# Two-layer graph network on one core: the row sums' half copied before the relu, three low parts taken before the fold, neighbouring row sums in halves, small layer-norm and degree operations moved to GpSimd, and 16 more native column blocks

## The chip, the cores and the metric

The kernel runs on one core of one Trainium2 chip. The metric is the time of one execution on the device in microseconds (us), the median of several runs. Engines go by short names: PE is TensorE (PEld its weight loads), DVE is VectorE, ACT is ScalarE, POOL is GpSimd, SP is SyncE, whose queue only issues loads here.

## The reference

`x` is 10000 x 128, `adj` is 10000 x 10000 in float32 and is used by both layers:

```
h  = relu(layernorm(x))
x1 = x + relu(adj @ (items @ Wi.T + bi) + (h @ Wu.T + bu))
h2 = relu(layernorm(x1))
d  = (adj + I).sum(axis=1) ** -0.5          # 0 where infinite
s  = h2 @ Wo.T + bo
out = x1 + d[:, None] * ((adj + I) @ (d[:, None] * s))
```

The second layer needs row sums of the whole of `adj`, and features `s` that exist only for rows whose first layer is finished.

## The kernel before

**Tiling.** The rows of `adj` are cut into 20 blocks b of 512 (the last has 272), the columns into 20 blocks g of 512. A block of 512 x 512 is loaded as two units of 128 partitions x 1024 elements (512 KB): unit u holds two chunks of 128 columns of `adj`, each with the block's 512 rows along the free axis. There are 40 units to a row block; unit 39 has one chunk of 16 rows.

**Products.** PE multiplies at float32 accuracy in one of two ways. A *split* unit is rounded by ACT into a high part (`round_up`, L426), and DVE or POOL subtracts that from the raw unit to give the low part (`take_low`, L614 on DVE, L330 on POOL); then each chunk takes three matmuls, high with `h_high`, high with `h_low` (L754), and low with `h_high` (L761). A *native* unit is multiplied as float32 straight from the raw buffer (L745) and needs neither part. `NATIVES[b]` says how many column blocks g are native in row block b (47 in all), `NATIVE_ORDER` which ones; their whole features lie in parts of `s_high` and `s_low` that are not yet used.

**Two passes.** The first pass goes over all 20 row blocks. For each unit it adds the first layer's product into PSUM bank z1 and, where the column block's second features exist already (g < min(b, 16), "known"), the second layer's product into z2, with three more matmuls a chunk. It also adds every unit to the row sums `acc`, 128 x 1024 in PSUM (`row_sum`, L626 for the first unit, L629 for the others; on DVE). The second pass loads the remaining column blocks again and does only the second layer.

**Who takes the low parts.** In blocks b < 14 (`SHARED`) POOL takes those of the odd units and DVE those of the even ones; from b = 14 DVE takes all. A POOL low part also waits for the low part of the split unit before it.

**Buffers.** Raw units lie in 7 buffers. SP loads unit t when unit t - 7 has been added to the row sums and its low part is taken (or its native product done). High and low parts lie in rings of 4: the high part of split unit n waits for PE's use of n - 4, and so does the low part.

**Order.** Each engine's program is written out by hand: a loop over the 40 units k of a block, with the small work of the block before put at fixed k. At the boundary between blocks:

- ACT, at k = 3 (after the high parts of units 0 to 2): `take_z(b-1)`, which waits for the end of z1 and applies relu and bias (`r_t`, L443), waits for z2 and copies it (`part`, L449), and then waits for all 40 row sums and copies half of `acc` to `fold` (L451).
- DVE, at k = 0: the low part of unit 0 if it is one of DVE's, then `fold_sums(b-1)` (L618), which adds the other half of `acc` to `fold` after ACT's copy; then unit 0 overwrites `acc`.
- PE starts a block only when `r_t` of the block before is made; at k = 2 it multiplies `fold` with ones (L784, the degrees).

**Small work, by k:** DVE does layer-norm statistics of x at k = 3 (`ln_start`, L547 to L556), `shift_u` = -mean * rstd at 7 (`ln_shift`, L561), degrees at 10 (L566, L571), the first residual and its statistics at 14 (L585, L547), `d_sb` at 16 (`scales`, L576) and the second `shift` at 19 (L561). POOL raises to the power -1/2 (`power`, L321) at k = 4, 11 and 15, each ahead of its next low part.

## Time and profile before

| | |
|---|---|
| time before, median of 3 runs | 2405.06 us (2404.99 to 2415.74) |
| the profiled execution's own time | 2403.12 us |
| its span | 2401.3 us |
| granted clock of TensorE, mean | 0.992 |

The span is cut here at the starts of ACT's relu (L443), one for each row block: block 0 runs from 34.1 to 105.7 us, blocks 1 to 9 from there to 844.9, 10 to 13 to 1214.8, 14 to 18 to 1734.1, block 19 to 1796.3, and the second pass from there to 2401.3. Line numbers are those of the kernel before. In a row, "out<-in" names the tile written and those read; a clock of 1.00 is the engine's full 2.4 GHz.

### The profile page before, as it was taken

The numbers are of one execution on the slowest core, as the hardware profiler recorded it, in microseconds if no ns is written. First come the engines' busy times: TensorE is split into PE (matmuls) and PEld (weight loads), VectorE is DVE, ScalarE is ACT, GpSimd is POOL, SyncE is SP. The second block draws the span as 40 slices with busy tenths as digits, with TensorE's granted clock in tenths as the row PEclk, the third lists the DMA queues.
The fourth block names the chain that finished last, engine by engine and source line by source line (L and its number), as shares of the span: only waits on it lengthen the run. The fifth ranks groups of instructions, "written<-read, shape, count | busy, mean of one in ns | idle before, by whom it ended". The sixth has DMA issues, their size and how long they took to land.

```text
span 2401.3 us, 30379 instructions
## 1 busy us (share of the span) xinstructions
PE 2314.5 (96%) x10126; PEld 1803.3 (75%) x10126; DVE 2185.6 (91%) x2480; ACT 1325.1 (55%) x1517; POOL 661.1 (28%) x351
## 2 busy tenths in 40 slices
PE   7999999989999999999999999999999999999998
PEld 5555666667777777777877778787797788888877
DVE  7899998999999988998899999898898999999998
ACT  3334444545555555555545444444457777777775
POOL 1234444554655555554510000000001000000001
PEclk8999999999999999999999999999999999999999
DMA  8888888777777777776756656565579999999997
GB/s 284 308 292 280 268 278 275 253 258 255 257 247 254 252 237 241 243 236 215 244 201 210 226 195 220 197 215 201 171 228 348 403 397 398 382 394 394 387 395 298
DMA packets 193426, 662.67 MB, mean 276 GB/s; under 512 B 22562, under 2 KB 23122, under 8 KB 193268
## 3 DMA queue, kind: packets, MB, share of 16 engines
q1 hardware_dynamic: 174944, 620.45, 73.4%
q10 hardware_dynamic: 13396, 24.27, 2.8%
q0 software_dynamic: 4928, 16.01, 1.8%
q8 instruction: 80, 1.31, 0.2%
q14 instruction: 78, 0.64, 0.1%
HBM read 641.74 MB, written 16.01 MB: 274 GB/s over the span
## 4 chain that ended last, share of the span: by engine, by line
PE 68%; DVE 16%; issue 11%; POOL 3%; DMA 2%; ACT 1%; DVEq 0%; SPq 0%; POOLq 0%; ACTq 0%
PE z L754 42%; PE z L761 22%; DVE acc L629 10%; POOL adj_low L330 2%; DVE adj_low L614 2%; PE z L745 2%; DMA adj<-in_adj_main 1%; DVE acc L626 1%; DVE fold L618 1%; PE ps_s L805 1%; PE ps_r L776 0%; DVE stats L547 0%; DMA s_high<-x_in 0%; DVE stats_u L547 0%; PE z L831 0%
## 5 line engine op out<-in xcount | busy, mean ns | idle before, releaser
L426 ACT ACTIVATE adj_high<-adj 128x1024 fp32r<-128x1024 f32 (+1 forms) x1138 | 1161.4, 1028 | 948.1 <-PE z L754 595.5
L614 DVE TENSOR_TENSOR adj_low<-adj,adj_high 128x1024 fp32r<-128x1024 f32 (+3 forms) x919 | 1082.1, 1187 | 80.7 <-ACT adj_high L426 54.3
L629 DVE TENSOR_TENSOR acc<-acc,adj 128x1024 f32<-128x1024 f32 (+1 forms) x780 | 926.7, 1188 | 27.6 <-DVE acc L629 0.9
L754 PE MATMUL z<-adj_high,h_high 128*128 128x512 f32 (+1 forms) x1692 | 685.4, 406 | 0.0
L330 POOL TENSOR_TENSOR adj_low<-adj,adj_high 128x1024 fp32r<-128x1024 f32 x219 | 527.2, 2407 | 534.5 <-DVE adj_low L614 404.2
L754 PE MATMUL z<-adj_high,h_low 128*128 128x512 f32 (+1 forms) x1692 | 650.0, 385 | 0.0
L761 PE MATMUL z<-adj_low,h_high 128*128 128x512 f32 (+1 forms) x1692 | 529.2, 392 | 63.6 <-POOL adj_low L330 34.6
L754 PE MATMUL z<-adj_high,s_high 128*128 128x512 f32 (+1 forms) x1280 | 496.4, 389 | 1.9 <-ACT adj_high L426 1.9
L754 PE MATMUL z<-adj_high,s_low 128*128 128x512 f32 (+1 forms) x1280 | 492.9, 386 | 0.0
L761 PEld LDWEIGHTS z<-adj_low,h_high 128*128 128x128 f32 x1692 | 306.6, 188 | 165.0 <-POOL adj_low L330 59.5
L761 PE MATMUL z<-adj_low,s_high 128*128 128x512 f32 (+1 forms) x1280 | 390.6, 386 | 0.7 <-DVE adj_low L614 0.3
L754 PEld LDWEIGHTS z<-adj_high,h_high 128*128 128x128 f32 x1692 | 318.9, 188 | 89.8 <-issue 26.4
L754 PEld LDWEIGHTS z<-adj_high,h_low 128*128 128x128 f32 x1692 | 318.9, 188 | 68.2 <-issue 12.0
L754 PEld LDWEIGHTS z<-adj_high,s_high 128*128 128x128 f32 x1280 | 241.5, 189 | 56.3 <-issue 5.8
L761 PEld LDWEIGHTS z<-adj_low,s_high 128*128 128x128 f32 x1280 | 238.8, 189 | 51.9 <-DVE adj_low L614 3.9
L754 PEld LDWEIGHTS z<-adj_high,s_low 128*128 128x128 f32 x1280 | 241.7, 189 | 47.6
L321 POOL TENSOR_TENSOR rstd_u<-var_u,minus_half 128x4 f32<-128x4 f32 x20 | 25.2, 1259 | 427.0 <-DVE var_u L556 425.6
L745 PE MATMUL z<-adj,s_high 128*128 128x512 f32 x200 | 92.7, 606 | 7.4 <-DMA s_high<-x 7.4
L618 DVE TENSOR_TENSOR fold<-acc,fold 128x512 f32<-128x512 f32 (+1 forms) x20 | 13.6, 679 | 81.6 <-ACT fold L451 81.6
L745 PE MATMUL z<-adj,s_low 128*128 128x512 f32 x176 | 79.4, 593 | 0.8 <-ACT r_t L443 0.8
L321 POOL TENSOR_TENSOR dpow<-deg,minus_half 128x4 f32<-128x4 f32 x20 | 36.9, 1844 | 140.5 <-DVE deg L571 140.5
L745 PEld LDWEIGHTS z<-adj,s_high 128*128 128x128 f32 x200 | 38.5, 194 | 48.0 <-issue 46.4
(89 smaller groups left out, 800.5 us busy)
## 6 DMA issues: line engine op xcount, KB each, us to landing
adj<-in_adj_main SPq DMA_DIRECT2D x1146, 512.0 KB, 4.7
adj<-in_adj_rest SPq DMA_DIRECT2D x46, 272.0 KB, 3.0
x_in<-in_x ACTq DMA_DIRECT2D x40, 256.0 KB, 4.2
adj<-in_item_t SPq DMA_DIRECT2D x10, 512.0 KB, 7.2
x_dram<-x ACTq DMA_DIRECT2D x20, 256.0 KB, 3.7
out_dram<-normed POOLq DMA_DIRECT2D x19, 256.0 KB, 5.0
part_dram<-part ACTq DMA_DIRECT2D x18, 256.0 KB, 2.0
x<-x_dram POOLq DMA_DIRECT2D x10, 256.0 KB, 6.3
```

The costliest lines, as they stand in the source:

```text
L321: pool.tensor_tensor(dst[:, :], src[:, :], minus_half[:, :], ALU.pow).then_inc(S[signal], 1)
L330: pool.tensor_tensor(low(t), raw(t), high(t).bitcast(F32), ALU.subtract).then_inc(pool_lows, 1)
L426: act.activation(high(t), raw(t), ACT.Copy).then_inc(highs_made, 1)
L614: dve.tensor_tensor(low(t), raw(t), high(t).bitcast(F32), ALU.subtract).then_inc(lows_made, 1)
L618: dve.tensor_tensor(fold[:, 0:width(e)], acc[:, 0:width(e)], fold[:, 0:width(e)], ALU.add).then_inc(S["fold_made"], 1)
L626: dve.tensor_copy(acc[:, 0:t.cols], raw(t)).then_inc(row_sums, 1)
L629: dve.tensor_tensor(acc[0:t.rows, 0:t.cols], acc[0:t.rows, 0:t.cols], raw(t), ALU.add).then_inc(row_sums, 1)
L745: last = pe.matmul(z[:, 0:w], chunk(whole_of(t.g), j % CHUNKS)[0:t.rows, :], raw(t)[:, i * w:(i + 1) * w], start=starts and i == 0, stop=e ...
L754: last = pe.matmul(z[:, 0:w], chunk(features[k], first + i)[0:t.rows, :], high(t)[:, i * w:(i + 1) * w], start=starts and i == 0 and k == ...
L761: last = pe.matmul(z[:, 0:w], chunk(features[0], first + i)[0:t.rows, :], low(t)[:, i * w:(i + 1) * w], start=False, stop=ends and i == le ...
L805: last = pe.matmul(ps_s[0:rows, c * F:(c + 1) * F], turned[:, c * P:c * P + rows], wo[:, :], start=True, stop=True)
```

## The change

Five edits in one.

1. Sixteen more column blocks are native: 63 instead of 47, one or two more in each of row blocks 0 to 9.
2. ACT's copy of half of the row sums becomes a function of its own, `half_of_sums`, still at k = 3 but ahead of `take_z`.
3. At k = 0 DVE takes the low parts of its own units among 0, 1 and 2 before `fold_sums`.
4. A row sum with another row sum right before or behind it is issued as two instructions of 512 columns, each waiting only for its own half; the semaphore `row_sums` counts 2 for a unit.
5. `shift` and `d_sb` are made by POOL, right behind the power that they need; DVE makes `minus` = -mean beside the variance. DVE's stages at k = 7, 16 and 19 are gone.

```diff
--- before.py
+++ after.py
@@ -24,9 +24,10 @@
 RAW = 7
 RING = 4
 HELD = 16
-NATIVES = [11, 10, 8, 6, 5, 4, 2, 1, 0, 0, 0, 0, 0, 0, 0, 0, 0, 0, 0, 0]
+AHEAD = 3
+NATIVES = [12, 11, 9, 8, 7, 6, 4, 3, 2, 1, 0, 0, 0, 0, 0, 0, 0, 0, 0, 0]
 SHARED = 14
-NATIVE_ORDER = list(range(18, 7, -1))
+NATIVE_ORDER = list(range(18, 6, -1))
 BACK = (21, 25, 29)
 SCRATCH = 1024
 LN_EPS = 1e-5
@@ -147,9 +148,28 @@
 
 PLAN = all_units()
 SPLITS = [t for t in PLAN if t.split]
+
+
+def by_vector(t):
+
+    return t.split and not t.pool
+
+
+def halved():
+
+    out = set()
+    for units in FIRST_PASS:
+        low_first = [k >= AHEAD and by_vector(t) for k, t in enumerate(units)] + [True]
+        for k in range(1, UNITS):
+            if len(units[k].parts) == 2 and not (low_first[k] and low_first[k + 1]):
+                out.add(units[k].at)
+    return out
+
+
 FIRST_PASS = [[t for t in PLAN if t.phase == 1 and t.b == b] for b in range(BLOCKS)]
 SECOND_PASS = [[t for t in PLAN if t.phase == 2 and t.b == b] for b in range(BLOCKS)]
 SUMMED = sum(t.phase == 1 for t in PLAN)
+HALVED = halved()
 
 
 def gnn_two_layers(nc, x, adj_main, adj_edge, adj_rest, adj_corner, item_t, w_item_t, b_item4, w_user_t, b_user,
@@ -204,6 +224,7 @@
         stats = {k: sb(f"stats_{k}", [P, CHUNKS, 6]) for k in "u2"}
         shift = {k: sb(f"shift_{k}", [P, CHUNKS]) for k in "u2"}
         mv = {k: sb(f"mv_{k}", [P, CHUNKS, 2]) for k in "u2"}
+        minus = {k: sb(f"minus_{k}", [P, CHUNKS]) for k in "u2"}
         var = {k: sb(f"var_{k}", [P, CHUNKS]) for k in "u2"}
         rstd = {k: sb(f"rstd_{k}", [P, CHUNKS]) for k in "u2"}
         d_sb = sb("d_sb", [P, BLOCKS * CHUNKS])
@@ -239,8 +260,8 @@
         zeros_made = sem("zeros_made")
         part_in = [sem(f"part_in{i}") for i in range(2)]
         x1_in = [sem(f"x1_in{i}") for i in range(2)]
-        STAGES = ("u_stats", "u_aggr", "u_var", "u_rstd", "u_shift", "u_norm", "u_turned", "u_relu", "u_added",
-                  "z1_summed", "r_relu", "r_turned", "x1_made", "l2_stats", "l2_aggr", "l2_var",
+        STAGES = ("u_stats", "u_aggr", "u_minus", "u_var", "u_rstd", "u_shift", "u_norm", "u_turned", "u_relu", "u_added",
+                  "z1_summed", "r_relu", "r_turned", "x1_made", "l2_stats", "l2_aggr", "l2_minus", "l2_var",
                   "l2_rstd", "l2_shift", "h2_norm", "h2_turned", "h2_relu", "sup_mm", "sup_bias", "s_scaled",
                   "s_high", "s_made", "acc_half", "fold_made", "deg_mm", "deg_zero", "deg_safe", "deg_pow", "d_made",
                   "part_made", "zt_made", "zt_turned", "out_made", "back_high", "back_low")
@@ -297,7 +318,7 @@
                 else:
                     before = PLAN[t.at - RAW]
                     if before.phase == 1:
-                        sp.wait_ge(row_sums, before.at + 1)
+                        sp.wait_ge(row_sums, 2 * before.at + 2)
                     if before.split:
                         wait_low(sp, before)
                     else:
@@ -329,24 +350,32 @@
                     pool.wait_ge(lows_made, before.m + 1)
                 pool.tensor_tensor(low(t), raw(t), high(t).bitcast(F32), ALU.subtract).then_inc(pool_lows, 1)
 
+            def shifts(key, prefix, k):
+                power(rstd[key], var[key], prefix + "_var", prefix + "_rstd", k)
+                pool.wait_ge(S[prefix + "_minus"], done(k))
+                pool.wait_ge(S[prefix + "_rstd"], done(k))
+                pool.tensor_tensor(shift[key][:, :], minus[key][:, :], rstd[key][:, :], ALU.mult).then_inc(
+                    S[prefix + "_shift"], 1)
+
             def degree_power(e):
-                if e:
-                    pool.wait_ge(S["d_made"], done(e - 1))
                 power(dpow, deg1, "deg_safe", "deg_pow", e)
+                pool.wait_ge(S["deg_pow"], done(e))
+                pool.tensor_tensor(d_sb[:, e * CHUNKS:(e + 1) * CHUNKS], dpow[:, :], deg0[:, :],
+                                   ALU.subtract).then_inc(S["d_made"], 1)
 
             for b in range(BLOCKS):
                 for k, t in enumerate(FIRST_PASS[b]):
                     if k == 4:
-                        power(rstd["u"], var["u"], "u_var", "u_rstd", b)
+                        shifts("u", "u", b)
                     if b:
                         if k == 11:
                             degree_power(b - 1)
                         if k == 15:
-                            power(rstd["2"], var["2"], "l2_var", "l2_rstd", b - 1)
+                            shifts("2", "l2", b - 1)
                     if t.pool:
                         take_low(t)
             degree_power(LAST)
-            power(rstd["2"], var["2"], "l2_var", "l2_rstd", LAST)
+            shifts("2", "l2", LAST)
 
             pool.wait_ge(S["fold_made"], done(LAST))
             pool.wait_ge(S["deg_mm"], done(LAST))
@@ -433,6 +462,12 @@
                 act.wait_ge(S["h2_turned"], done(e))
                 act.activation(turned[:, 0:width(e)], ps_t[:, 0:width(e)], ACT.Relu).then_inc(S["h2_relu"], 1)
 
+            def half_of_sums(e):
+                act.wait_ge(row_sums, 2 * UNITS * (e + 1))
+                if e:
+                    act.wait_ge(S["deg_mm"], done(e - 1))
+                act.activation(fold[:, 0:width(e)], acc[:, width(e):2 * width(e)], ACT.Copy).then_inc(S["acc_half"], 1)
+
             def take_z(e):
                 if e:
                     act.wait_ge(S["z1_summed"], e)
@@ -447,8 +482,6 @@
                     if e > 1:
                         act.wait_ge(S["part_stored"], landed(e - 1))
                     act.activation(part[:, 0:width(e)], z2[:, 0:width(e)], ACT.Copy).then_inc(S["part_made"], 1)
-                act.wait_ge(row_sums, UNITS * (e + 1))
-                act.activation(fold[:, 0:width(e)], acc[:, width(e):2 * width(e)], ACT.Copy).then_inc(S["acc_half"], 1)
                 if e:
                     act.wait_ge(S["part_made"], e)
                     act.dma_start(part_dram[e][:, 0:width(e)], part[:, 0:width(e)]).then_inc(S["part_stored"], 16)
@@ -456,6 +489,7 @@
             for b in range(BLOCKS):
                 for k, t in enumerate(FIRST_PASS[b]):
                     if k == 3 and b:
+                        half_of_sums(b - 1)
                         take_z(b - 1)
                     if k == 11:
                         if b >= 2:
@@ -493,6 +527,7 @@
                 for k, t in enumerate(SECOND_PASS[b]):
                     if b == 0:
                         if k == 3:
+                            half_of_sums(LAST)
                             take_z(LAST)
                             act.wait_ge(S["u_norm"], done(LAST))
                             act.dma_start(x_in[:, :], x[LAST]).then_inc(S["xr_in"], 16)
@@ -552,29 +587,21 @@
                 last.then_inc(S[prefix + "_aggr"], 1)
                 dve.wait_ge(S[prefix + "_aggr"], done(k))
                 if k:
-                    dve.wait_ge(S[prefix + "_rstd"], done(k - 1))
+                    dve.wait_ge(S[prefix + "_shift"], done(k - 1))
+                dve.tensor_scalar(minus[key][:, :], mv[key][:, :, 0], -1.0, None, ALU.mult).then_inc(
+                    S[prefix + "_minus"], 1)
                 dve.tensor_scalar(var[key][:, :], mv[key][:, :, 1], LN_EPS, None, ALU.add).then_inc(
                     S[prefix + "_var"], 1)
 
-            def ln_shift(key, prefix, k):
-                dve.wait_ge(S[prefix + "_rstd"], done(k))
-                dve.scalar_tensor_tensor(out=shift[key][:, :], in0=mv[key][:, :, 0], scalar=-1.0, in1=rstd[key][:, :],
-                                         op0=ALU.mult, op1=ALU.mult).then_inc(S[prefix + "_shift"], 1)
-
             def degrees(e):
                 dve.wait_ge(S["deg_mm"], done(e))
+                if e:
+                    dve.wait_ge(S["d_made"], done(e - 1))
                 dve.tensor_scalar(deg0[:, :], ps_d[:, 0:CHUNKS], 1.0, 0.0, ALU.add, ALU.is_equal).then_inc(
                     S["deg_zero"], 1)
                 dve.wait_ge(S["deg_zero"], done(e))
-                if e:
-                    dve.wait_ge(S["deg_pow"], done(e - 1))
                 dve.scalar_tensor_tensor(out=deg1[:, :], in0=ps_d[:, 0:CHUNKS], scalar=1.0, in1=deg0[:, :],
                                          op0=ALU.add, op1=ALU.add).then_inc(S["deg_safe"], 1)
-
-            def scales(e):
-                dve.wait_ge(S["deg_pow"], done(e))
-                dve.tensor_tensor(d_sb[:, e * CHUNKS:(e + 1) * CHUNKS], dpow[:, :], deg0[:, :],
-                                  ALU.subtract).then_inc(S["d_made"], 1)
 
             def first_residual(e):
                 dve.wait_ge(S["r_turned"], done(e))
@@ -623,36 +650,40 @@
                 if k == 0:
                     if t.b:
                         dve.wait_ge(S["fold_made"], done(t.b - 1))
-                    dve.tensor_copy(acc[:, 0:t.cols], raw(t)).then_inc(row_sums, 1)
-                else:
-                    dve.wait_ge(row_sums, t.at)
-                    dve.tensor_tensor(acc[0:t.rows, 0:t.cols], acc[0:t.rows, 0:t.cols], raw(t), ALU.add).then_inc(
-                        row_sums, 1)
+                    dve.tensor_copy(acc[:, 0:t.cols], raw(t)).then_inc(row_sums, 2)
+                    return
+                if t.at in HALVED:
+                    for i in range(2):
+                        at = slice(i * width(t.b), (i + 1) * width(t.b))
+                        dve.wait_ge(row_sums, 2 * t.at - 1 + i)
+                        dve.tensor_tensor(acc[:, at], acc[:, at], raw(t)[:, at], ALU.add).then_inc(row_sums, 1)
+                    return
+                dve.wait_ge(row_sums, 2 * t.at)
+                dve.tensor_tensor(acc[0:t.rows, 0:t.cols], acc[0:t.rows, 0:t.cols], raw(t), ALU.add).then_inc(
+                    row_sums, 2)
 
             for b in range(BLOCKS):
                 for k, t in enumerate(FIRST_PASS[b]):
                     if k == 3:
                         dve.wait_ge(S["xu_in"], landed(b + 1))
                         ln_start(x_in, "u", "u", b)
-                    if k == 7:
-                        ln_shift("u", "u", b)
                     if b:
                         if k == 10:
                             degrees(b - 1)
                         if k == 14:
                             first_residual(b - 1)
-                        if k == 16:
-                            scales(b - 1)
-                        if k == 19:
-                            ln_shift("2", "l2", b - 1)
                         if k == 32:
                             support_bias(b - 1)
                         if k == 37:
                             second_features(b - 1)
-                    if t.split and not t.pool:
+                    if k == 0:
+                        for ahead in FIRST_PASS[b][:AHEAD]:
+                            if by_vector(ahead):
+                                take_low(ahead)
+                        if b:
+                            fold_sums(b - 1)
+                    if by_vector(t) and k >= AHEAD:
                         take_low(t)
-                    if k == 0 and b:
-                        fold_sums(b - 1)
                     row_sum(t, k)
 
             def take_sum(t):
@@ -694,10 +725,6 @@
                             degrees(LAST)
                         if k == 13:
                             first_residual(LAST)
-                        if k == 16:
-                            scales(LAST)
-                        if k == 18:
-                            ln_shift("2", "l2", LAST)
                         if k == 32:
                             support_bias(LAST)
                         if k == 36:
```

## Rows read from the trace of the kernel before

**Rows 1.** The page: busy time of each engine over the span.
```profile
PE 2314.5 (96%) x10126; PEld 1803.3 (75%) x10126; DVE 2185.6 (91%) x2480; ACT 1325.1 (55%) x1517; POOL 661.1 (28%) x351
```

**Rows 2.** Windows: stretch, length, busy (instructions) of PE PEld DVE ACT POOL, clock, DMA, GB/s.
```profile
105.70:844.90 739.20, 694.71 (x2795) 498.14 (x2796) 687.90 (x793) 367.43 (x452) 367.79 (x163) 1.00 0.79 264
844.90:1214.80 369.90, 364.10 (x1621) 292.77 (x1620) 334.59 (x368) 197.05 (x233) 201.31 (x88) 1.00 0.70 234
1214.80:1734.10 519.30, 508.10 (x2260) 414.32 (x2259) 481.76 (x553) 244.95 (x288) 28.55 (x15) 0.99 0.60 206
1796.30:2401.30 605.00, 594.55 (x2635) 478.70 (x2634) 538.17 (x554) 447.03 (x444) 38.32 (x65) 1.00 0.98 379
...
417.20:499.60 82.40, 77.93 (x313) 55.21 (x312) 76.63 (x88) 40.82 (x51) 40.73 (x18) 1.00 0.77 255
...
844.90:933.90 89.00, 87.34 (x388) 69.70 (x387) 81.86 (x92) 49.32 (x59) 50.44 (x23) 1.00 0.73 244
```

**Rows 3.** Chain of waits in block 5: start, us, eight split matmuls.
```profile
459.25 1.83 PE z L754 x8
```

**Rows 4.** Timeline in block 5: a native column block and what follows it.
```profile
418.43 3.59 PE L745 MATMUL z<-adj,s_low 128*128 128x512 f32 x8
...
421.86 0.95 PE L784 MATMUL ps_d<-ones_col,fold 128*128 128x1 f32 x8
```

**Rows 5.** Waits in blocks 1 to 9: who <- released by, us in total, times, longest.
```profile
PEld z L761 <- POOL adj_low L330: 50.4, 50, 2.0
...
DVE fold L618 <- ACT fold L451: 29.2, 9, 4.8
PEld z L761 <- DVE adj_low L614: 24.9, 29, 1.6
```

**Rows 6.** Waits over the whole span.
```profile
DVE fold L618 <- ACT fold L451: 81.6, 20, 6.6
...
ACT r_t L443 <- PE z L761: 21.6, 17, 3.6
```

**Rows 7.** Timeline around the boundary from block 15 to block 16.
```profile
1524.08 0.69 ACT L443 ACTIVATE r_t<-z,bu 128x512 f32<-128x512 f32 x1 [1.16 <-PE z L761]
...
1526.56 0.69 DVE L618 TENSOR_TENSOR fold<-acc,fold 128x512 f32<-128x512 f32 x1 [5.41 <-ACT fold L451]
...
1528.49 1.22 DVE L614 TENSOR_TENSOR adj_low<-adj,adj_high 128x1024 fp32r<-128x1024 f32 x1
1529.63 1.23 DVE L629 TENSOR_TENSOR acc<-acc,adj 128x1024 f32<-128x1024 f32 x1
1529.77 0.73 PE L761 MATMUL z<-adj_low,h_high 128*128 128x512 f32 x2 [2.09 <-DVE adj_low L614]
```

**Rows 8.** Groups by line and shape: count, busy us, mean ns, idle before.
```profile
L330 POOL TENSOR_TENSOR adj_low<-adj,adj_high 128x1024 fp32r<-128x1024 f32 x219 | 527.2, 2407 | 534.5 <-DVE adj_low L614 404.2 <-ACT adj_high L426 112.6 <-PE z L761 17.7
L585 DVE TENSOR_TENSOR x<-ps_r,x_in 128x512 f32<-128x512 f32 x19 | 12.9, 681 | 0.0
```

**Rows 9.** Small operations by line: duration in ns, min/median/max.
```profile
L561 DVE SCALAR_TENSOR_TENSOR shift_u<-mv_u,rstd_u x20: 152/1529/1543, 49.1 to 1746.7; 128x4 f32<-128x4 f32 x20
...
L556 DVE TENSOR_SCALAR var<-mv x20: 170/170/171, 133.8 to 1814.3; 128x4 f32<-128x4 f32 x20
```

**Rows 10.** Timeline in block 5, where the second layer norm starts.
```profile
450.28 1.23 DVE L614 TENSOR_TENSOR adj_low<-adj,adj_high 128x1024 fp32r<-128x1024 f32 x1
450.45 1.92 POOL L321 TENSOR_TENSOR rstd<-var,minus_half 128x4 f32<-128x4 f32 x1 [2.11 <-DVE var L556]
...
451.43 2.56 DVE L629 TENSOR_TENSOR acc<-acc,adj 128x1024 f32<-128x1024 f32 x2
452.35 2.39 POOL L330 TENSOR_TENSOR adj_low<-adj,adj_high 128x1024 fp32r<-128x1024 f32 x1
...
453.90 0.86 DVE L576 TENSOR_TENSOR d_sb<-dpow,deg 128x4 f32<-128x4 f32 x1
...
454.79 0.74 PE L761 MATMUL z<-adj_low,h_high 128*128 128x512 f32 x2 [0.22 <-POOL adj_low L330]
```

## The prediction

> **What bounds the kernel now.** I read the page first. PE is busy 96% of the span and DVE 91% [rows 1]; neither share says which one sets the time, so the windows come next, one for each kind of stretch.
>
> The second pass takes 605.00 us with the DMA engines busy 98% of it, against 60 to 79% in the stretches before [rows 2]. The change touches nothing in it but the first block's boundary, so I take it as fixed. Everything is decided in the 1700 us of row blocks 0 to 18.
>
> There the question is how far PE is from its own pace. Eight split matmuls take 1.83 us of the chain, 0.228 us each [rows 3]; a native column block starts at 418.43 and what follows it at 421.86, 3.43 us later [rows 4]. A fresh split column block is 4 chunks x 3 matmuls x 0.228 = 2.74 us, a known one (both layers) twice that, 5.47 us, a native one 3.43 us. The block's other matmuls, transposes and short last unit I put at 3.3 us net: block 10 below leaves no room for much more. From the kernel's own counts:
>
> - blocks 1 to 9 hold 45 known, 36 native and 99 fresh column blocks: 246.2 + 123.5 + 270.8 + 29.7 = 670.1 us of pace, in 739.2 us [rows 2]: 69.1 us lost, 7.7 a block.
> - blocks 10 to 13 hold 46 known and 34 fresh: 357.8 us of pace in 369.9: 12.1 us lost, 3.0 a block. Block 10 alone: 85.3 in 89.0, 3.7 lost.
> - blocks 14 to 18 hold 77 known and 23 fresh: 500.6 in 519.3: 18.7 us lost, 3.7 a block.
>
> So PE's pace is the floor, and about 100 us lie above it. The waits say where from: in blocks 1 to 9 PE's weight loads wait 50.4 us for POOL's low parts and 24.9 us for DVE's [rows 5], which together is the loss. There DVE is busy 687.9 us and idle 29.2 us more for the fold [rows 2, 5], 717 of 739: it is late because it is full. In blocks 10 to 13 it is busy 334.6 of 370 [rows 2], and the loss is under half. From block 14 DVE is busy 481.8 of 519.3 [rows 2], and its idle time is again the fold's: 81.6 us over 20 boundaries [rows 6]. One boundary shows what that does. DVE stands still 5.41 us, from 1521.15, until ACT's copy is there, which stands behind relu and `part`; then come fold, copy, and only at 1528.49 unit 1's low part, for which PE waited 2.09 us [rows 7]. ACT has made the high parts of units 0 to 2 by 1522.92, where its idle time begins.
>
> **The change, part by part.**
>
> *Native blocks.* Each of 16 costs PE 3.43 - 2.74 = 0.69 us more: +11.1 us of pace (10.4 of it in blocks 1 to 9, 0.7 in block 0). Each takes one DVE low part (1.2 us) and one POOL low part (2.4 us) away, and two of ACT's high parts, which are not near any limit. Nothing hides the 11.1 us, since PE's pace is the floor.
>
> *Small operations.* `shift` takes DVE 1.53 us at the median and 0.152 at least [rows 9]; `d_sb` takes 0.86 us in block 5 and ends at 454.76, with POOL's low part (454.74) [rows 10]. So the long ones start inside a POOL low part and cannot run beside it. For blocks below 14 DVE loses up to 1.53 + 1.53 + 0.86 = 3.9 us and gains two `minus`, like `var` 0.17 each [rows 9]: -3.5 us a block. From block 14 POOL is idle and the same edit is worth +-0.1 us. POOL gains three small multiplications or subtractions a block. No row shows one; the bounds are 0.15 us (the same on DVE) and the power's 1.92 us [rows 10], which there includes waiting for DVE's low part to end at 451.51; I take 0.9 us each. Behind the power stands POOL's next low part, and behind that PE: at 452.35 and 454.79 [rows 10]. If PE has no slack there, each of three a block delays it by the whole of it; over 13 blocks that is 39 places, 0 to 75 us. In most blocks I expect DVE, and POOL with it, to be ahead of PE by then, so I count these inside the loss that stays.
>
> The Trainium skill (GPSIMD Engine Reference, Key points) says that GpSimd shares its SBUF interfaces with VectorE and contends with DVE instructions that have two SBUF inputs or run in a 2-port mode. The trace agrees for `shift` (1.53 against 0.152 us), and by the rule the edit moves the collision to POOL's new operations against DVE's low parts and does not abolish it; the sum would be the same as above, with more weight on the upper bound of the three places.
>
> *Halves.* Two row sums in a row start 2.56 - 1.23 = 1.33 us apart [rows 10], a row sum behind a low part 1.14 us [rows 7]: the wait for the sum before costs 0.19 us. A 128x512 operation of DVE from PSUM takes 0.681 us [rows 8]; if halves overlap as the independent pair does (by 1.23 - 1.14 = 0.09), a sum in two halves takes 2 x 0.59 = 1.18. In a low-sum-sum pattern this is 2.36 for 1.14 + 1.33 = 2.47, -0.1 us a pair; among native units -0.15 a unit. With nearly all of 38 units in each of blocks 0 to 13 halved (about 530 in all) DVE gets some 2 to 3 us a block. The other bound is that halves do not overlap: 2 x 0.68 + 0.2 = 1.56, +0.2 a sum, +8 us a block. I take the first, as `low` and `sum` do overlap [rows 7].
>
> *Boundary.* ACT idles 1.16 us before relu [rows 7] and 21.6 us over 17 boundaries [rows 6], so a copy of 0.59 us ahead of relu is mostly free; in the 3 others ACT was late already and PE gets relu 0.6 us later, and in some of blocks 2 to 8 the row sums end about as relu starts: +1 us in all, 6 at most. DVE then takes the low parts of units 1 and 2 in its idle time, folds at about 1524 instead of 1526.56, and unit 1 stops no one. The 2.1 us go, and with them, I expect, the dip of the clock behind such a wait (0.99 over blocks 14 to 18, 1.00 in the two stretches before [rows 2]). Row sums 0 to 2 come after three low parts, but no later than now, so their buffers and SP's loads are not late.
>
> *What stays.* In blocks 1 to 9 DVE falls by 3.5 + 1.2 to 2.4 + 2 + the fold's 3 us. In block 5: 76.6 busy [rows 2] becomes about 70, against a pace of 74.5 + 1.4 = 75.9. That is more slack than block 10 has now (81.9 busy, pace 85.3), and block 10 loses 3.7 us. So I let blocks 1 to 9 keep 3.8 us each, 34 of the 69.1: -35 us. Blocks 10 to 13 keep 8 of 12.1 (the boundary goes, the stalls behind the second layer norm stay): -4. Blocks 14 to 18 keep 1.2 each of 18.7: -12.7. Block 19, with the same boundary (the longest idle time is 6.6 us [rows 6]): -2.5.
>
> Sum: +11.1 - 35 - 4 - 12.7 - 2.5 + 1 = -42 us. The rows come from an execution of 2403.12 us (span 2401.3), 1.9 below the median shown, 2405.06; from the median the forecast is 2363 us.
>
> **The rivals.**
>
> *A, half of it.* POOL's small work holds PE at the three places. At 0.7 us each, 27 us of the gain go: 2390. For it: PE waits for POOL low parts twice as long as for DVE's [rows 5], and block 10 to 13 have the same stalls although DVE has slack. Against: POOL idles 534 us before its low parts [rows 8].
>
> *B, halves are a pure loss.* If two halves cost DVE 1.56 us, blocks 0 to 13 get 8 us of DVE work instead of losing 2.5. In block 5 DVE is then at 80, above the pace of 75.9, and the block ends near 82, as before; blocks 1 to 9 gain nothing and 10 to 13 nothing: 2405 - 12.7 - 2.5 + 0.7 + 1 = 2391, and about half way from 2363 if halves cost 2 x 0.68 = 1.36. The Trainium skill (VectorE: DVE Perf Modes, the TRN2 errata) says that SBUF latency is exposed between instructions, so that many small tiles pay per tile what a large one pays once; by that rule halves lose, and the rows show its size, 2 x 0.681 - 1.23 = 0.13 us, less than the 0.19 of the dependence.
>
> *C, slower.* Blocks 1 to 13: every shift and `d_sb` on POOL meets DVE's low part, is held up to 1.2 us, and PE sees all of it. The gain of 42 us is gone at 42 / 39 = 1.1 us a place; at 1.5 us the time is 2363 + 58 = 2421. For it: the power on POOL took 1.92 us and ended 0.86 us after DVE's low part, and PE waited behind it [rows 10]. Against: DVE leads by more when it has less to do.
>
> *D, the natives take what the rest gives:* the stalls are a pattern of handing over, not of DVE's load, and blocks 1 to 9 keep 6.5 us each: -10.6 instead of -35, 2387.
>
> **How the numbers follow.** The forecast 0.58, A 0.12, B 0.12, D 0.11, C 0.07. Below the forecast the bound is PE's pace with 1.5 us lost in every block: 21 more us in blocks 1 to 9, 2 in 10 to 13 and 2 behind them, 2338. The range reaches from there to just past A and B, 2338 to 2392. About 0.5%, 12 us, is what a measurement of this kernel can tell from no change: faster means below 2393. The forecast, most of A, B and D lie there: 0.83; within 0.5% 0.11 (the rest of A, B, D, the mild end of C); slower 0.06.
>
> **What would show it.** L618's idle time falls from 81.6 us to under 25, and its start moves ahead of relu's end. PEld's waits for low parts in blocks 1 to 9 fall from 75 to about 35. Block 5 ends in about 79.7 us, block 16 in about 103 instead of 105.8. The second pass stays at 605. Pairs of halves start about 0.59 us apart: near 0.78 is B. POOL's multiplications are near 0.9 us: 2 us and PE waits behind them are C. The prediction is wrong if PE's waits for POOL do not fall, or if blocks 0 to 9 lose more than the natives' 11 us allow.

## The result, and the profile after

The changed kernel takes 2326.16 us (median of 4 runs, 2322.66 to 2329.96) against 2405.96: ratio 0.966, interval [0.963, 0.969]. The forecast was 2363 us, with 2338 to 2392 as its range. The direction was right; the gain of about 80 us is nearly twice the 42 us forecast, and the time lies below the range.

The page after has PE busy 99% of a span of 2323.0 us, and the chain that ended last now runs over PE for 90% of it, where it was 68%, with DVE 16%, before. The windows, cut at the relus as before, are those of blocks 1 to 9, 10 to 13, 14 to 18, the second pass, block 5 and block 10:

```profile
107.50:797.20 689.70, 684.81 (x2735) 491.44 (x2735) 657.55 (x1101) 336.42 (x423) 338.84 (x175) 1.00 0.83 283
797.20:1157.70 360.50, 360.14 (x1622) 293.62 (x1621) 340.05 (x515) 196.63 (x233) 208.57 (x100) 1.00 0.73 240
1157.70:1658.80 501.10, 501.10 (x2260) 411.52 (x2259) 482.92 (x560) 244.24 (x288) 31.02 (x30) 1.00 0.65 213
...
1717.10:2323.00 605.90, 595.16 (x2635) 480.29 (x2633) 537.17 (x553) 445.95 (x444) 39.28 (x67) 0.99 0.98 379
393.80:470.00 76.20, 76.20 (x304) 54.50 (x303) 73.47 (x123) 36.63 (x47) 37.37 (x19) 1.00 0.83 285
797.20:883.50 86.30, 86.13 (x388) 69.95 (x387) 83.26 (x129) 49.34 (x59) 52.02 (x26) 1.00 0.77 250
```

Against [rows 2]: blocks 1 to 9 take 49.5 us less, 10 to 13 9.4, 14 to 18 18.2, block 19 3.9 (58.3 after 62.2), the second pass 0.9 more, and what lies before the first cut 1.8 more. Blocks 14 to 18 take 501.1 us where PE's pace, by the prediction's count, is 500.6, and PE is busy in all of it: next to nothing is left to gain there without changing PE's work. In blocks 1 to 9 the pace rose to 680.5 by the native blocks, so 9.2 us lie above it; before, 69.1 us lay above 670.1.

The one row of PE's weight loads waiting for a low part in blocks 1 to 9 after (who <- released by, us, times, longest), to be held against the 50.4 and 24.9 us of [rows 5]:

```profile
PEld z L788 <- POOL adj_low L351: 5.3, 5, 1.6
```

No row of PE waiting for DVE's low part is left there, and over the whole span the fold waits 0.9 us, in two places, where it waited 81.6 us [rows 6]. DVE still stands, but elsewhere: its waits for ACT's high parts grew from 54.3 to 104.6 us over the span. It now stands because it is ahead, and PE doesn't wait for it.

The boundary from block 15 to 16, timeline of ACT and DVE with one of PE's (start, us, instruction), as in [rows 7]:

```profile
1450.98 2.35 DVE L641 TENSOR_TENSOR adj_low<-adj,adj_high 128x1024 fp32r<-128x1024 f32 x2
...
1453.87 0.58 ACT L469 ACTIVATE fold<-acc 128x512 f32<-128x512 f32 x1
1454.00 1.23 DVE L641 TENSOR_TENSOR adj_low<-adj,adj_high 128x1024 fp32r<-128x1024 f32 x1 [0.67 <-ACT adj_high L455]
...
1455.13 0.69 ACT L478 ACTIVATE r_t<-z,bu 128x512 f32<-128x512 f32 x1 [0.67 <-PE z L788]
1455.14 0.68 DVE L645 TENSOR_TENSOR fold<-acc,fold 128x512 f32<-128x512 f32 x1
...
1458.55 0.62 PE L788 MATMUL z<-adj_low,h_high 128*128 128x512 f32 x2
```

The copy ends at 1454.45 and relu still starts when z1 is ready; DVE folds at 1455.14, beside the relu and not 2.5 us behind its start as in [rows 7] (1526.56 against 1524.08); PE takes unit 1's low part at 1458.55 without a wait, where it had waited 2.09 us.

TensorE's clock has a part in this. In the trace before, PE ran at the full clock for about 2 us behind that wait of 2.09 us; then the granted clock fell to the lower of its two levels, 1.2 instead of 2.4 GHz. The window of that stretch of the kernel before (columns as in [rows 2]):

```profile
1531.90:1535.60 3.70, 3.70 (x11) 2.86 (x10) 3.63 (x13) 1.06 (x1) 1.01 (x1) 0.54 0.79 258
```

Matmuls that follow each other in 0.23 us elsewhere take 0.43 us there. Over blocks 14 to 18 the clock is 0.99 before and 1.00 after. Of the 18.2 us by which these blocks got shorter, 11.2 were time in which PE was not busy (519.3 - 508.10), and 7.0 lay in its busy time (508.10 - 501.10); about 5 of these 7 are the clock, by an estimate from 1% of 519.3 us.

### The profile page after: what moved, and what is told of

It is laid out like the page before. It is cut to its first block, busy times and chain, and to the rows that moved or that the text cites. A ratio compares the mean times of both kernels' runs of the same rounds, so it can differ in the third digit from the quotient of the medians.

```text
span 2323.0 us, 30735 instructions
## 1 busy us (share of the span) xinstructions
PE 2293.0 (99%) x10062; PEld 1794.2 (77%) x10062; DVE 2160.0 (93%) x2974; ACT 1288.8 (55%) x1485; POOL 642.6 (28%) x395
## 4 chain that ended last, share of the span: by engine, by line
PE 90%; DVE 4%; DMA 2%; issue 2%; POOL 1%; ACT 0%; ACTq 0%; DVEq 0%; POOLq 0%; SPq 0%
PE z L781 52%; PE z L788 26%; PE z L772 9%; DVE adj_low L641 1%; DVE acc L659 1%; DMA adj<-in_adj_main 1%; PE ps_s L832 1%; PE z L858 1%; PE ps_t L798 1%; PE ps_r L803 1%; POOL adj_low L351 1%; PE ps_d L811 1%; DMA s_high<-x 1%; DMA fold<-s_dram 0%; POOL rstd L342 0%
## 5 line engine op out<-in xcount | busy, mean ns | idle before, releaser
L641 DVE TENSOR_TENSOR adj_low<-adj,adj_high 128x1024 fp32r<-128x1024 f32 (+2 forms) x903 | 1084.1, 1212 | 129.9 <-ACT adj_high L455 104.6
L781 PE MATMUL z<-adj_high,h_high 128*128 128x512 f32 (+2 forms) x1628 | 660.7, 407 | 0.0
L659 DVE TENSOR_TENSOR acc<-acc,adj 128x512 f32<-128x512 f32 x1060 | 654.5, 685 | 4.3 <-DMA adj<-in_adj_main 1.6
L781 PE MATMUL z<-adj_high,h_low 128*128 128x512 f32 (+2 forms) x1628 | 623.5, 384 | 0.0
L788 PE MATMUL z<-adj_low,h_high 128*128 128x512 f32 (+2 forms) x1628 | 497.2, 385 | 3.8 <-POOL adj_low L351 3.8
L781 PEld LDWEIGHTS z<-adj_high,h_high 128*128 128x128 f32 (+1 forms) x1628 | 305.8, 188 | 87.7 <-issue 26.6
L781 PEld LDWEIGHTS z<-adj_high,h_low 128*128 128x128 f32 (+1 forms) x1628 | 306.0, 188 | 66.3 <-issue 13.4
L788 PEld LDWEIGHTS z<-adj_low,h_high 128*128 128x128 f32 (+1 forms) x1628 | 301.1, 188 | 69.5 <-POOL adj_low L351 8.7
L662 DVE TENSOR_TENSOR acc<-acc,adj 128x1024 f32<-128x1024 f32 (+2 forms) x250 | 276.4, 1106 | 0.0
L772 PEld LDWEIGHTS z<-adj,s_high 128*128 128x128 f32 x272 | 51.1, 189 | 54.3 <-issue 51.0
L772 PEld LDWEIGHTS z<-adj,s_low 128*128 128x128 f32 x232 | 43.9, 193 | 54.0 <-issue 51.0
```

Of the source, the lines that this page charges most:

```text
L641: dve.tensor_tensor(low(t), raw(t), high(t).bitcast(F32), ALU.subtract).then_inc(lows_made, 1)
L659: dve.tensor_tensor(acc[:, at], acc[:, at], raw(t)[:, at], ALU.add).then_inc(row_sums, 1)
L662: dve.tensor_tensor(acc[0:t.rows, 0:t.cols], acc[0:t.rows, 0:t.cols], raw(t), ALU.add).then_inc(row_sums, 2)
L772: last = pe.matmul(z[:, 0:w], chunk(whole_of(t.g), j % CHUNKS)[0:t.rows, :], raw(t)[:, i * w:(i + 1) * w], start=starts and i == 0, stop=e ...
L781: last = pe.matmul(z[:, 0:w], chunk(features[k], first + i)[0:t.rows, :], high(t)[:, i * w:(i + 1) * w], start=starts and i == 0 and k == ...
L788: last = pe.matmul(z[:, 0:w], chunk(features[0], first + i)[0:t.rows, :], low(t)[:, i * w:(i + 1) * w], start=False, stop=ends and i == le ...
```

## The experiments

Two theories were set against each other. LAG: while DVE stands and waits at the fold, it falls behind PE, and most of the loss of every block follows from that one wait. LOAD: in blocks 1 to 9 DVE is simply full, and each microsecond of work taken off it counts until PE's pace is reached. A third, HANDOVER, came up on the way and is told with its experiment.

Four edits were taken apart: each alone on the kernel before ("alone"), and each undone in the changed kernel ("undone"). Each ratio is to the kernel before as it was measured beside that run (medians 2405.96 to 2410.35 us), so it can't be worked out from the medians in the table. The columns with blocks are lengths of those stretches, in us, in the one profiled execution; that of the kernel before, 2403.12 us, was faster than these medians.

| kernel | median us | ratio [95%] | blocks 1-9 | 10-13 | 14-18 |
|---|---|---|---|---|---|
| before | 2405.96 | 1 | 739.2 | 369.9 | 519.3 |
| changed | 2326.16 | 0.966 [0.963, 0.969] | 689.7 | 360.5 | 501.1 |
| boundary alone | 2354.94 | 0.9778 [0.9764, 0.9793] | 718.5 | 362.5 | 501.2 |
| small operations alone | 2400.15 | 0.9965 [0.9955, 0.9975] | 731.8 | 368.8 | 524.3 |
| halves alone | 2401.61 | 0.9975 [0.9965, 0.9985] | 731.6 | 370.2 | 521.1 |
| natives alone | 2393.49 | 0.9939 [0.9923, 0.9956] | 721.9 | 370.6 | 523.0 |
| boundary undone | 2378.95 | 0.9878 [0.9863, 0.9892] | 710.5 | 368.8 | 524.2 |
| small operations undone | 2332.31 | 0.968 [0.9666, 0.9695] | 694.8 | 362.0 | 501.1 |
| halves undone | 2330.36 | 0.9672 [0.9658, 0.9686] | 695.3 | 361.0 | 501.5 |
| natives undone | 2333.91 | 0.9687 [0.9671, 0.9703] | 701.5 | 360.2 | 501.2 |

The last column needs a caution. The four kernels that keep the old boundary (small operations, halves, natives alone, and boundary undone) take 521.1 to 524.3 us in blocks 14 to 18, more than the 519.3 before. The time in which PE isn't busy is the same in them, 10.6 to 11.7 us against 11.2; what grew is its busy time, at a clock of 0.98 to 0.99. So these 2 to 5 us are not shown to be a cost of the edits. The clock differs between executions of one kernel too: its mean over whole executions of the kernel before ran from 0.986 to 0.993.

**Boundary alone**: the native counts of before, `HALVED` empty, the small operations where they were. Shown are the lines of the first two, against the changed kernel, with the long list cut off:

```diff
-NATIVES = [12, 11, 9, 8, 7, 6, 4, 3, 2, 1, 0, 0, ...
+NATIVES = [11, 10, 8, 6, 5, 4, 2, 1, 0, 0, 0, 0, ...
-HALVED = halved()
+HALVED = set()
```

> The kernel before with the boundary edit alone (half of the row sums copied ahead of the relu, low parts of units 0 to 2 ahead of the fold). Theory LAG: the 3 to 6.6 us for which DVE stands at a boundary put it behind PE, and it stays behind into the middle of the block, so that most of the loss of every block, also of blocks 10 to 13, comes from this one wait: 2405 - 10 (blocks 10 to 13) - 18 (14 to 18) - 4 (19) - 28 or more (1 to 9) = 2345 or less. Theory LOAD: in blocks 1 to 9 DVE is full, and every microsecond taken off it counts until PE's pace is reached; then this edit is worth its 29 us of idle time there and as above elsewhere, about 2345 too, but blocks 10 to 13 stay near 3 us of loss each. My recorded working: 2405 - 12.7 - 4 - 2.5 - about 10 = 2376.

The boundary alone gives 2.2% of the change's 3.4%; 2354.94 us is 10 us longer than the time of either theory. From block 10 on it does most of the work: 18.1 us in blocks 14 to 18 and 7.4 in 10 to 13, which keep 1.2 us of loss each (LOAD said 3). That is LAG's side. In blocks 1 to 9 it gives 20.7 us, less than either theory.

**Small operations alone** (the power's results multiplied and subtracted on POOL, `minus` on DVE).

> The kernel before with the small operations moved to GpSimd alone. LOAD: DVE loses 3.5 us a block in blocks 1 to 9, -31 us, nothing elsewhere: 2374. LAG: the stand at the boundary remains and sets the loss: -8 us or less, 2397 and up. Rival C of the prediction (GpSimd's added work holds PE): slower than 2405, PE's waits for GpSimd's low parts above 50 us in blocks 1 to 9.

0.35% faster, with blocks 1 to 9 7.4 us shorter: near LAG's bound, far from LOAD's 31 us, and not slower. PE's weight loads wait 41.4 us for POOL's low parts there, not over 50 as rival C has it. DVE's busy time in these blocks falls by 687.90 - 668.47 = 19.4 us. The three operations had taken it 31.7 us in all, `minus` costs 3.5, and DVE's 145 whole low parts now take 191.6 us instead of 184.5: 7.1 us come back as low parts being held by POOL.

```profile
106.10:837.90 731.80, 692.61 (x2794) 500.22 (x2795) 668.47 (x784) 366.32 (x453) 380.02 (x190) 1.00 0.81 267
```

The changed kernel's trace in block 5 shows how. First the rows of the two new `shift` operations (ns, min/median/max), then the timeline of POOL and DVE behind the second layer norm, as in [rows 10]:

```profile
L357 POOL TENSOR_TENSOR shift_u<-minus_u,rstd_u x20: 198/1147/1151, 46.0 to 1664.1; 128x4 f32<-128x4 f32 x20
L357 POOL TENSOR_TENSOR shift<-minus,rstd x20: 198/200/315, 132.0 to 1737.2; 128x4 f32<-128x4 f32 x20
```

```profile
423.17 1.22 DVE L641 TENSOR_TENSOR adj_low<-adj,adj_high 128x1024 fp32r<-128x1024 f32 x1
423.34 1.91 POOL L342 TENSOR_TENSOR rstd<-var,minus_half 128x4 f32<-128x4 f32 x1 [2.10 <-DVE var L593]
...
424.31 2.48 DVE L659 TENSOR_TENSOR acc<-acc,adj 128x512 f32<-128x512 f32 x4
...
425.40 0.20 POOL L357 TENSOR_TENSOR shift<-minus,rstd 128x4 f32<-128x4 f32 x1
...
425.55 2.40 POOL L351 TENSOR_TENSOR adj_low<-adj,adj_high 128x1024 fp32r<-128x1024 f32 x1
...
426.70 2.33 DVE L641 TENSOR_TENSOR adj_low<-adj,adj_high 128x1024 fp32r<-128x1024 f32 x1
```

The power ends 0.86 us after DVE's low part does (425.25 against 424.39), as before. The second `shift` itself takes 0.20 us, as `d_sb` does at the median; the first, `shift_u`, takes 1.15 at the median (in block 5 it starts at 401.89, inside a low part of DVE that ends at 402.98). The collision has moved: DVE's next low part starts inside POOL's, takes 2.33 instead of 1.22 us and ends 1.08 us after POOL's (429.03 against 427.95). The four halves, which read PSUM and one SBUF tensor, run beside POOL's low part at full pace: (2.48 - 0.68) / 3 = 0.60 us from start to start.

**Halves alone.**

> The kernel before with row sums in halves alone. If halves overlap (start to start 0.59 us) DVE loses 2 to 3 us in each of blocks 0 to 13: LOAD says 2385, LAG says 2398 to 2405. If halves do not overlap (0.68 to 0.78 us) DVE gains 1 to 8 us a block: 2410 to 2450.

They overlap (0.60 us), so the pure loss of rival B is excluded, and are worth 0.25%, in LAG's range of 2398 to 2405. Blocks 1 to 9 are 7.6 us shorter, 0.8 us a block, about a third of the 2 to 3 us that DVE was to save. DVE's busy time there rises all the same, from 687.90 to 696.42 us: the 0.10 us between two dependent sums had counted as idle (18.0 us before the row sums in these blocks, 0.9 now). Busy time can't be used to judge this edit.

**Natives alone.**

> The kernel before with the 16 more native column blocks alone. PE's pace grows by 11 us. LOAD: DVE has 1.2 to 2.4 us less in blocks 1 to 9, of which PE gives nothing back as DVE is the bound: about -15 us there, +1 in block 0: 2391. LAG: the loss stays as it is and the pace is added: 2416.

0.6% faster. Blocks 1 to 9 are 17.3 us shorter although PE's pace grew by 10.4 us: 27.7 us of stalls went for 15 column blocks, 1.8 us for each, against 0.69 us of pace. LAG, with 2416, fails here; LOAD, with 2391, is near.

**Each undone in the changed kernel.** The same edits in reverse; for the boundary this is:

```diff
-AHEAD = 3
+AHEAD = 1
...
                     act.activation(part[:, 0:width(e)], z2[:, 0:width(e)], ACT.Copy).then_inc(S["part_made"], 1)
+                half_of_sums(e)
...
-                        half_of_sums(b - 1)
                         take_z(b - 1)
```

> The changed kernel with the boundary edit undone, the other edits kept. LAG: most of the loss comes back: DVE stands 2 to 5 us at 20 boundaries, blocks 14 to 18 +18 us, 10 to 13 +10, 1 to 9 +20 or more: 2326 + 50 = 2376 or more. LOAD: DVE has slack in blocks 1 to 9 by the three other edits and catches up: +18 +4 +10 = 2358.

> The changed kernel with shift and scale back on DVE, its natives, halves and boundary kept. LOAD: block 5 has DVE at 72.7 + 3.5 = 76.2 against 76.2 us of the block, so blocks 1 to 9 lose 0.5 to 2 us each: +5 to +15, 2331 to 2341. LAG: the lead from the boundary covers it: within 3 us of 2326.

> The changed kernel with whole row sums. DVE has 2 to 3 us more in each of blocks 0 to 13. LOAD: +5 to +12 us, most in blocks 1 to 6 with many native units: 2331 to 2338. LAG: within 3 us of 2326. If halves were a loss: below 2326.

> The changed kernel with the 47 native column blocks of before. PE's pace is 11 us shorter. If DVE keeps up without the 16 (LAG): 2315, faster than the changed kernel. LOAD: DVE has 1.2 to 2.4 us more in blocks 1 to 9 than the 82 to 97% it is busy now, block 5 72.7 + 2.5 = 75.2 against a pace of 74.5: the stalls return in part, 2322 to 2335.

Undoing the boundary brings back 2.2%, in every stretch, 20.8 us of it in blocks 1 to 9: 2378.95 us is LAG's number, not LOAD's 2358. The three others bring back 0.1 to 0.3% each, nearly all in blocks 1 to 9 (5.1, 5.6 and 11.8 us). These are small: their intervals overlap that of the changed kernel. Without the small operations or the natives the time lies in LOAD's range; without the halves it lies between the two theories. The edits taken alone add up to the whole, 2.2 + 0.35 + 0.25 + 0.6 = 3.4%; undone, they take back 2.2 + 0.2 + 0.1 + 0.3 = 2.8%, so the three smaller ones may share a part of what they give.

**Which half of the boundary edit.** The two halves, each alone on the kernel before. Against boundary alone, the first ("copy first") has only this edit:

```diff
-AHEAD = 3
+AHEAD = 1
```

The second ("lows first") keeps `AHEAD = 3` and puts `half_of_sums` back behind the relu and `part`, by the two other edits shown for the boundary undone.

> The kernel before with only the copy of half of the row sums moved ahead of the relu; DVE still takes one low part at most before the fold. If what counts is when the fold may begin, DVE's idle time falls from 82 us to 20 to 30 and most of the boundary edit's 54 us comes from this: 2360 to 2370. If what counts is that DVE's low parts of units 1 and 2 are early, it is worth half or less: 2380 and up. PE could also be late where ACT was late already: +0.6 us at 3 boundaries.

> The kernel before with only the low parts of units 0 to 2 taken ahead of the fold; the copy stays behind relu and part. Row sums start as late as before, by 1526.56 in the boundary of rows 7. DVE's idle time falls by one low part (1.2 us) a boundary below block 14 and by two (2.4 us) from there: 82 to about 45 us. By idle time 2408 - 25 to 30 = about 2380; if early low parts are the point, blocks 14 to 18 come to PE's pace (501 us) by this alone and the time is 2360 to 2370.

Copy first alone: 2355.24 us, ratio 0.9769 [0.9755, 0.9784], as much as both together. Lows first alone: 2385.03 us, 0.9892 [0.9875, 0.9908]; blocks 1 to 9 take 733.4 us, 14 to 18 507.7. Rows of the waits, first of copy first, then of lows first:

```profile
DVE fold L648 <- ACT fold L464: 26.0, 18, 3.1
...
ACT r_t L473 <- PE z L801: 12.4, 18, 1.6
```

```profile
DVE fold L647 <- ACT fold L464: 35.6, 19, 3.0
```

With copy first DVE still stands 26.0 us, yet the time is as short as with both. The copy costs ACT little: its wait for z1 falls from 21.6 us [rows 6] to 12.4, which covers 9.2 of the 11.6 us that 20 copies of 0.58 us take. With lows first the idle time is nearly as short, but less than half of the gain comes: 46.0 us less idle time gave 25.3 us, where 55.6 us less gave 55.1, both against the runs of the kernel before beside them (2410.35). The traces show what differs. With lows first the fold starts 2.48 us behind the relu and the new block's first row sum 3.3 us behind it at nearly all boundaries, as before; with copy first, at the boundaries behind blocks 9 to 17, the row sum starts 0.18 us behind the relu. So what counted goes with how early DVE could begin the new block's row sums, and not with idle time alone. One rival can be struck off: later row sums free the raw buffers later, but ACT's wait for loads is no longer with lows first (163.7 us) than with copy first (168.0) or before (171.2). Why late row sums cost as much as they do is not shown further.

**What fills blocks 1 to 9.** A third theory, HANDOVER, says that DVE's low part and POOL's exclude each other, and that the two one after the other, 1.2 + 2.4 us, bound a run of split units. On the boundary-alone kernel, in blocks 1 to 9, either odd units' row sums or POOL's low parts leave out their second half. Both compute less than the reference asks. The line of each, first of the row sums, then of POOL's low parts:

```diff
+                to = width(t.b) if 1 <= t.b <= 9 and k % 2 else t.cols
...
+                to = width(t.b) if 1 <= t.b <= 9 else t.cols
```

> The kernel before with the boundary edit, and in blocks 1 to 9 the row sums of odd units leave out their second 512 columns (so the degrees of those rows miss them). DVE has 20 x 0.55 = 11 us a block less, none of it in low parts. LOAD (DVE as a whole is what is full in blocks 1 to 9): their 718.5 us fall to near PE's pace, 670 to 680. HANDOVER (what bounds runs of split units is DVE's low part and POOL's low part one after the other, 1.2 + 2.4 us, since they exclude each other, while PE needs only 2.74 us for the pair): less than half of the 48 us above the pace goes, 695 or more.

> The kernel before with the boundary edit, and in blocks 1 to 9 POOL's low parts leave out their second 512 columns (PE multiplies what the buffer held). POOL's low part falls from 2.4 to about 1.25 us, DVE's work is unchanged. HANDOVER: blocks 1 to 9 fall from 718.5 us to near PE's pace, 670 to 685. LOAD: DVE is as full as before, so they stay above 705.

Windows of blocks 1 to 9: boundary alone, then short row sums, then short POOL low parts.

```profile
106.40:824.90 718.50, 689.44 (x2794) 501.22 (x2795) 688.99 (x794) 367.45 (x452) 369.19 (x163) 1.00 0.82 271
```

```profile
107.80:792.80 685.00, 677.99 (x2794) 501.35 (x2795) 634.49 (x794) 365.48 (x453) 368.82 (x163) 1.00 0.85 284
```

```profile
106.30:796.50 690.20, 679.53 (x2794) 502.78 (x2795) 658.58 (x794) 366.63 (x453) 219.36 (x163) 1.00 0.85 283
```

Both theories fail as stated: 685.0 is under HANDOVER's 695, 690.2 under LOAD's 705. The one relief takes away 69%, the other 58%, of the 48.4 us above the pace of 670.1. The third row shows the link: with POOL's work cut and DVE's unchanged, DVE's busy time falls by 30.4 us. About that much of it was DVE held by POOL: its three small operations (`shift_u`, `shift`, `d_sb`) take 8.6 us there instead of 31.5, its whole low parts 179.2 instead of 185.6.

With short row sums the same is seen from the other side. The sums themselves take 91 us less, but DVE's busy time falls by 54.5 only. Its whole low parts in blocks 1 to 9 (count | busy us, mean ns | idle before):

```profile
L644 DVE TENSOR_TENSOR adj_low<-adj,adj_high 128x1024 fp32r<-128x1024 f32 x146 | 218.2, 1495 | 24.3 <-ACT adj_high L450 23.8 <-PE z L802 0.5
```

They took 185.6 us in boundary alone, 32.6 less. 62 of them last over 1.5 us, where 10 did: DVE's low parts met POOL's more often. So DVE's work and POOL's low parts are one shared chain, and time taken off either shortens it, by 33.5 us for 54.5 us of DVE's busy time. These two are single comparisons of two executions each, but the differences are far above the 1 to 2 us between executions.

**A better mixture?** Since early low parts had no share of their own in the kernel before, the changed kernel was run with one unit ahead; with one below block 14 and three from there; and with this and one native block fewer in row blocks 3, 4, 5 and 8. The lines of the last:

```diff
+def ahead_of(b):
+    return 1 if b < SHARED else 3
-NATIVES = [12, 11, 9, 8, 7, 6, 4, 3, 2, 1, 0, 0, ...
+NATIVES = [12, 11, 9, 7, 6, 5, 4, 3, 1, 1, 0, 0, ...
```

> The changed kernel with only DVE's low part of unit 0 ahead of the fold, as before, and the copy still ahead of the relu. The copy alone was worth what the whole boundary edit was: if the early low parts add nothing with the other edits either, 2326 within 3 us, blocks 14 to 18 1 to 2 us longer, 10 to 13 as much shorter. If the other edits live on the lead that they give, blocks 1 to 9 lose 5 us or more: 2331 and up.

> The changed kernel with one low part ahead of the fold in blocks below 14, where POOL takes the odd ones, and three from block 14. The better half of each of the two versions by block: 2 to 3 us faster than the changed kernel, 2323. If block 10 to 13 lost time in the boundary version for another reason: no difference.

> As the one with mixed low parts, and with one native column block fewer in each of row blocks 3, 4, 5 and 8, in which 47 and 63 native blocks gave the same time. PE's pace is 2.8 us shorter; if stalls stay below 1 us a block there, 2 us faster still, 2321. If a native block is worth as much in stalls as it costs in pace, as in those four blocks with two fewer, no difference.

2328.52 us (0.9672 [0.9657, 0.9686]), 2325.93 (0.9662 [0.9646, 0.9677]) and 2327.83 (0.967 [0.9656, 0.9685]): none can be told from the changed kernel, and none beats it. By stretches the early low parts do have a share here, in both directions: with one unit ahead blocks 1 to 9 take 694.7 us (689.7 in the changed kernel), 10 to 13 358.4 (360.5), 14 to 18 503.0 (501.1).

## Why the forecast was too small

- **PE's pace as the floor, and the fixed second pass** were right: blocks 14 to 18 came out at 501.1 for 500.6, the second pass at 605.9 for 605.0.
- **The step that failed is "What stays".** I took block 10, where DVE has slack, as the measure of a loss that stays: 3.7 us a block, its stalls behind the second layer norm counted as local. They were not. Block 10 went from 89.0 to 86.3 us, for a pace of 85.3, in the changed kernel, and blocks 10 to 13 from 369.9 to 359.4, for a pace of 357.8, with the copy moved alone. The stand at the fold put DVE behind PE at the start of the block, and the stalls later in the block were in blocks 10 to 13 mostly the same lag. The yardstick was itself made in large part of the wait that the change removes. Block 10 takes 86.0 us with the copy moved alone, 0.7 above its pace.
- **By terms:** blocks 1 to 9 lost 60 us of stalls where I wrote 35; 10 to 13 9.4 for 4; 14 to 18 18.2 for 12.7; block 19 3.9 for 2.5. The stalls of blocks 1 to 9 are most of the miss, and they are not LAG's alone: taken alone, the boundary removed 20.7 us of them, the natives 27.7, the small operations 7.4 and the halves 7.6, in sum 63.4. With about 10 us for the boundary there, as in my working, I had both it and the natives too small. The native blocks' pace, +11.1, is a count of matmuls; no stretch contradicts it. For a later relu I had +1 us; PE's waits for it in blocks 1 to 9 grew from 0.8 to 1.4 us.
- **The clock** was named in the prediction and came out as forecast: 0.99 to 1.00 in blocks 14 to 18. I gave it no price; it is about 5 of the 18.2 us.
- **Natives** were costed as 11.1 us of pace against a low part each on DVE and POOL; alone they are a gain of 0.6%, 1.8 us of stalls for each column block in blocks 1 to 9. I had no term of its own for this.
- **Small operations:** I took 0.9 us for each on POOL; at the median `shift_u` takes 1.15, `shift` and `d_sb` 0.20. The rows agree with the rule on shared SBUF interfaces that I quoted from the Trainium skill (GPSIMD Engine Reference, Key points): what DVE lost in `shift` it now partly loses in low parts (2.33 for 1.22 us). So DVE's busy time fell by 2.2 us a block and not 3.5, and the block by 0.8. Why no more than 0.8 of the 2.2 arrived is not shown.
- **Halves:** start to start 0.59 forecast, 0.60 measured.
- **Rivals.** A and C are excluded by PE's waits for POOL's low parts, 5.3 us in blocks 1 to 9, and by the small operations alone, which did not slow the kernel; D by the 1.0 us a block that stayed there, for its 6.5; B by the 0.60 us. None was on the side on which the result fell: my lower end left 1.5 us of loss in each block, and 1.0 stayed in blocks 1 to 9, under 0.7 in 10 to 13, 0.1 from there.
- **The signs named ahead:** the fold waits 0.9 us (under 25 forecast), PE's weight loads wait 5.3 us for low parts in blocks 1 to 9 (about 35), block 5 takes 76.2 us (79.7), block 16 101.8 (about 103), the second pass 605.9 (605).
- **Open:** how much of the loss of blocks 1 to 9 is DVE's own work and how much its being held by POOL. The two experiments overlap (each changes how often the two meet), and no run does both.

## What to carry to other kernels

Before a wait's price is read from where an engine stands still, ask how far the engine is ahead of its consumer afterwards: 3 to 6.6 us of standing at a boundary were paid here in part as stalls later in the block, under other names. Don't use stretches that contain the same wait as the measure of what will stay. If a small producer stands behind a slower consumer's work on another engine, moving it ahead into that engine's idle time can be worth far more than its own length: here one copy of 0.58 us a block, moved ahead, gave two thirds of the gain.

## What the runs showed of the hardware

- A 128x4 multiplication of POOL takes 0.20 us, and 1.15 when it starts inside a DVE low part (`shift_u` in the changed kernel). The power of the same size takes 1.01 us, and 1.91 inside a DVE low part.
- DVE and POOL hold each other up until the other's instruction has ended when DVE's has two SBUF inputs, both ways round: DVE's low part of 1.22 us took 2.33 us behind POOL's, POOL's power 1.91 instead of 1.01 us behind DVE's. DVE's row sums, with one input in PSUM, ran beside a POOL low part without loss (four halves in 2.48 us).
- The granted clock of TensorE fell to 1.2 GHz about 2 us after PE had taken up work again behind a wait of 2.09 us; matmuls then followed each other in 0.43 instead of 0.23 us. With the wait gone, blocks 10 to 18 of the changed kernel have a clock of 1.00.
- Two DVE instructions that depend on each other start 1.33 us apart for 1024 columns, and independent ones 1.14; halves of 512 columns, each waiting for the second one back, 0.60. So a sum cut into two interleaved halves takes 1.20 us from start to start, less than the 1.33 of a dependent whole sum and 0.06 more than an independent one.
